# Decoder block: the third norm moved from GpSimd to ACT, x1's low parts from GpSimd to VectorE

## The edit

The third norm of sequence i - 1 is applied by two ACT activations (Identity, with scale and bias) between two pieces of the third head's key work. VectorE's `ln_finish(i - 1, 2)`, which gives it its bias, moves from behind `et_lo_parts(i, 2, 2)` to behind `key_sum(i, 2)`. The four low parts of x1 are subtracted by VectorE: the first inside the run of the first norm's applications, the second behind `m_lo_part(i, 2)`, the others in `linear` at s = 5 and s = 8.

```diff
@@ ACT
+            def x3_norm(i):
+                act.wait_ge(ln_nmr[2], i)
+                for t in range(CT_):
+                    activation(x2[:, t, :], x2[:, t, :], ACT.Identity, bias=nmr[:, 2, t:t + 1],
+                               scale=rstd[:, 2, t:t + 1]).then_inc(ln_done[2], 1)
@@ ACT heads
                 exp_keys(i, 2, [3])
+                if ffn:
+                    x3_norm(i)
                 et_hi_parts(i, 2, 2)
@@ GpSimd linear
-                    if s == 8:
-                        x1_split_lo(i, 3)
@@ GpSimd heads
                 root(i, 0)
-                if ffn:
-                    x3_norm(i, 0)
-                x1_split_lo(i, 0)
-                if ffn:
-                    x3_norm(i, 1)
-                x1_split_lo(i, 1)
                 q_normed(i, 0)
                 q_normed(i, 1)
-                x1_split_lo(i, 2)
@@ VectorE
+            def x1_split_lo(i, c):
+                dve.wait_ge(x1_hi, i * CH + c + 1)
+                v.tensor_tensor(c_part[:, LO, :, c * 512:(c + 1) * 512], xa[:, :, c * 512:(c + 1) * 512],
+                                c_part[:, HI, :, c * 512:(c + 1) * 512].bitcast(F32), ALU.subtract).then_inc(x1_lo, 1)
@@ VectorE linear
                     if s == 3:
                         m_lo_part(i, 3)
+                    if s in (5, 8):
+                        x1_split_lo(i, 2 if s == 5 else 3)
@@ VectorE heads
                 key_sum(i, 2)
+                if ffn:
+                    ln_finish(i - 1, 2)
                 residual(i, 3)
...
                 et_lo_parts(i, 2, 2)
-                if ffn:
-                    ln_finish(i - 1, 2)
                 ln_finish(i, 0)
                 for c in range(CH):
                     for t in range(CT_):
                         ln_apply(xa, 0, t, slice(c * 512, (c + 1) * 512))
                     if c == 0:
                         et_lo_parts(i, 2, 3)
+                    elif c == 1:
+                        x1_split_lo(i, 0)
                     elif c == 2:
                         et_lo_parts(i, 3, 0)
...
                 m_lo_part(i, 2)
+                x1_split_lo(i, 1)
                 q_factors(i, 1)
```

More of the change, by code:

```diff
@@ L232, in build @@
         gate_order = sem("gate_order")
-        x3_begun = sem("x3_begun")
+        x2_normed = sem("x2_normed")
         a_summed, mean_ready = sem("a_summed"), sem("mean_ready")
@@ L929, in xv_make @@
                     tt(xv[:, h % 2, t, :], xa[:, t, cols], vb[:, cols], ALU.mult).then_inc(xv_made, 1)
[L931 to L934, removed]
             def root(r, which):
@@ L945, in q_normed @@
                    ALU.mult).then_inc(q_norm, 1)
[L947 to L952, removed]
             def linear(i, nxt):
```

## The program it belongs to

```python
x = _layernorm(x + attn(x, bv_q, bv_k, bv_v))           # causal tanh-like attention, 4 heads of 512
x = _layernorm(x + xattn(x, ctx, ctx, Wq, Wk, Wv, Wo, bo, g))  # linear attention over the 256 rows
x = _layernorm(x + ffn(x, router_w, A, B))              # 4 low-rank experts, top 2
# xattn: q, k, v = projections of the 256 rows to 512, 8 heads of 64
#   qh = softmax(qh over the head's 64) * 64**-0.5 ; kh = softmax(kh over the 2048 columns)
#   context = kh @ vh^T ; out = Wo @ (context^T @ qh) + bo ; out / norm(out) * g * sqrt(256)
```

## Baseline

| | |
|---|---|
| median of 3 runs | 2640.33 us (2638.0 to 2640.78) |
| profiled execution, its time and span | 2637.93 us, 2636.2 us |
| PE busy | 2444.9 us, 93% |
| DVE busy | 2009.7 us, 76% |
| ACT busy | 1423.7 us, 54% |
| POOL busy | 1090.3 us, 41% |
| chain that ended last, by engine | PE 63%, DVE 17%, ACT 9%, issue 8%, POOL 1% |

### One profiled run, no edit

One profiled execution on the slowest core, in us unless ns is written; L12 is line 12 of the kernel. 1 busy time (PEld: TensorE's weight loads), 2 busy tenths in 40 slices (PEclk: granted clock), 3 DMA queues, 4 the chain that ended last, 5 costly groups with the idle time before them and its releaser, 6 DMA issues.

```text
span 2636.2 us, 50347 instructions
## 1 busy us (share of the span) xinstructions
PE 2444.9 (93%) x15300; PEld 2094.0 (79%) x15300; DVE 2009.7 (76%) x4446; ACT 1423.7 (54%) x4722; POOL 1090.3 (41%) x865
## 2 busy tenths in 40 slices
PE   4999999999999999999999999999999999999996
PEld 3887887878878787787878878788787887878785
DVE  6687877777787877877878787777878778778775
ACT  2373754737457383663736547374473735638363
POOL 4161542625336163452625426253362534526241
PEclk7999999999999999999999999999999999999997
DMA  5120211202112121121202212021120211211000
GB/s 194 41 81 17 89 73 65 89 25 78 69 65 89 46 76 49 65 97 65 78 21 81 81 65 89 15 83 73 65 89 37 77 57 65 89 73 63 35 34 33
DMA packets 51404, 176.33 MB, mean 67 GB/s; under 512 B 5024, under 2 KB 5152, under 8 KB 46752
## 3 DMA queue, kind: packets, MB, share of 16 engines
q1 hardware_dynamic: 51104, 172.70, 17.3%
HBM read 139.13 MB, written 33.55 MB: 66 GB/s over the span
## 4 chain that ended last, share of the span: by engine, by line
PE 63%; DVE 17%; ACT 9%; issue 8%; POOL 1%; DMA 0%; ACTq 0%; DVEq 0%; SPq 0%; POOLq 0%
PE bank L354 14%; PE bank L356 13%; PE bank L355 13%; PE bank L365 6%; PE bank L376 6%; PE bank L398 3%; ACT e_buf L746 3%; PE bank L492 2%; PE bank L518 2%; DVE xa L1188 2%; PE bank L548 2%; DVE e_buf L1265 1%; DVE qmin L1256 1%; DVE t_part L1138 1%; DVE xd L1081 1%
## 5 line engine op out<-in xcount | busy, mean ns | idle before, releaser
L746 ACT ACTIVATE e_buf<-bank,qmin 128x64 f32<-128x64 f32 x1024 | 311.7, 333 | 159.8 <-DVE e_buf L1265 159.6
L354 PE MATMUL bank<-ct_part,t_part 128*128 128x256 f32 x1024 | 315.8, 308 | 40.2 <-DVE t_part L1138 39.1
L354 PE MATMUL bank<-m_part,t_part 128*128 128x256 f32 x1024 | 313.3, 306 | 31.9 <-DVE t_part L1315 31.2
L944 POOL TENSOR_TENSOR e_buf<-e_buf,qrden 128x512 f32<-128x512 f32 x256 | 270.4, 1059 | 127.2 <-DVE qrden L1280 120.1
L698 ACT ACTIVATE t_part<-bank 128x512 fp32r<-128x512 f32 x256 | 149.8, 599 | 302.5 <-PE bank L356 281.5
L355 PE MATMUL bank<-ct_part,t_part 128*128 128x256 f32 x1024 | 295.2, 288 | 0.0
L356 PE MATMUL bank<-ct_part,t_part 128*128 128x256 f32 x1024 | 294.8, 288 | 0.0
L356 PE MATMUL bank<-m_part,t_part 128*128 128x256 f32 x1024 | 288.9, 282 | 0.0
L355 PE MATMUL bank<-m_part,t_part 128*128 128x256 f32 x1024 | 288.8, 282 | 0.0
L1138 DVE TENSOR_TENSOR t_part<-bank,t_part 128x512 fp32r<-128x512 f32 x256 | 173.3, 689 | 135.0 <-ACT t_part L698 133.7
L939 POOL TENSOR_TENSOR rstd<-ve,minus_half 128x2 f32<-128x2 f32 x48 | 33.1, 690 | 572.6 <-DVE ve L1179 572.6
(11 more groups left out here) (153 smaller groups left out, 7238.9 us busy)
## 6 DMA issues: line engine op xcount, KB each, us to landing
xt_buf<-in_xt SPq DMA_DIRECT2D x64, 512.0 KB, 4.7
raw<-in_ctx SPq DMA_DIRECT2D x64, 512.0 KB, 5.8
xa<-in_x SPq DMA_DIRECT2D x64, 512.0 KB, 3.9
raw<-in_ctxt SPq DMA_DIRECT2D x64, 512.0 KB, 3.8
out<-x SPq DMA_DIRECT2D x32, 1024.0 KB, 4.0
vb<-in_bv_v SPq DMA_DIRECT2D x1, 1024.0 KB, 8.0
x<-in_bt SPq DMA_DIRECT2D x1, 1024.0 KB, 8.8
x<-in_art SPq DMA_DIRECT2D x1, 544.0 KB, 8.6
```

The lines of the kernel that those rows point to most:

```text
L354: mm(dst, stat(HI), mov(HI), start=first, stop=False)
L746: one = activation(e_buf[:, o + h * LD:o + (h + 1) * LD], bank("q", s)[:, h * LD:(h + 1) * LD], ACT.Exp, bias=qmin[:, s % 2, h:h + 1], sca ...
L944: tt(v, v, qrden[:, n % 2, :].unsqueeze(2).to_broadcast([P, LH, LD]), ALU.mult).then_inc(q_norm, 1)
```

## Expected

TensorE was taken to stall twice a round on key low parts that VectorE makes late. A net 0.7 us over 15 rounds, about 11 us, with the other low parts' delays returned or counted as nothing, made 2640 into 2630 us, between 2606 and 2646.

## Measured

About level: a run takes 0.23% more time than it did.

Over 9 runs the changed kernel took 2645.06 us (median, 2640.88 to 2648.53) against 2638.95 us for the kernel before in 9 runs of the same sessions: a ratio of 1.0023, 95% interval 1.0013 to 1.0033. That is 6 us slower, where 11 us faster was forecast; it lies at the upper end of the range.

What follows compares the result with a forecast made beforehand.

Steps and rivals of the forecast that it cites:

- GpSimd's third norm and low parts slow VectorE's norm applications from 4.3 to 8.7 us a round.: First norm on VectorE: eight applications take 8.7 us beside GpSimd's work instead of 4.3; the change empties GpSimd there.
- ACT's gap of 6.05 us holds two norms of about 2.05 us.: ACT, idle 6.05 us ahead of its key copy: two norms come to 4.1 us and fit.
- The first stall vanishes and the second grows, net 0.7 us a round.: TensorE's waits for key low parts before the linear stage, 1.3 and 2.5 us a round: net gain 0.7 us.
- The second low part's 1.2 us of delay is returned, because the last M low part runs free.: Query chain: 1.2 us delay returned when the fourth M low part runs free, 0.42 us instead of 1.61.
- the loss as a possibility: Second and third low parts both paid in full: each round loses 2.4 less 0.7 us, ending near 2666 us.
- it took the wait for ACT as given: First low part, ahead of key low part (3,0), waits for ACT's high part, ending at 1394.2 whatever VectorE saves.

## Review

### Why the prediction was wrong

The main cause of the measured outcome: the first x1 low part, put on VectorE ahead of the key low part for which TensorE waits, waits 1.84 us for ACT's high part and then takes 1.23 us, and so brings back the TensorE stall that the third norm's move to ACT removes. With the norm's move alone the kernel took 2572.7 us instead of 2638; with that move and only this low part on VectorE 2628.8 us; with the whole change but this low part behind the key low part 2583 us instead of 2645. The gain of 65 us was there and was spent, 56 to 62 us on this place and 16 to 19 us on the place of the second low part.

The forecast was a gain of 0.7 us a round, 11 us in all, at the keys alone, with nothing lost behind them. At the keys it was right. Two things turned it into a loss. The second low part, put at nothing, took the 0.8 us of every loop round back, 12 us in 15 rounds: with it put behind the third query minimum the kernel took 2626.2 us, 12 us less than before. And the first sequence and three rounds with more of the slower clock, for which the forecast had no term, cost 3.9 and 4.6 us in the profiles. That 2626.2 us lies so near the forecast of 2630 is in part luck, since the clock's falls changed in that kernel too.

Point by point:

- *GpSimd's third norm and low parts slow VectorE's norm applications from 4.3 to 8.7 us a round.* Right. The mean of one fell from 1,120 to 541 ns. Beside a GpSimd subtraction of 2.39 us two of them took 3.06 us instead of 1.00, and beside GpSimd's two third norms (4.24 us) 4.41 us: in both cases VectorE's pair ended 0.3 us behind GpSimd's operation. The Trainium skill, "SBUF — State Buffer", section "Who interferes with whom", says that a VectorE instruction in a two-port mode and a GpSimd instruction exclude each other for a whole instruction; the traces agree.
- *ACT's gap of 6.05 us holds two norms of about 2.05 us.* Right: the two took 4.09 us, and the key copy behind them still waited 1.20 us for TensorE.
- *The first stall vanishes and the second grows, net 0.7 us a round.* Right for the rounds of the loop that it was worked out from: 1.3 and 2.5 us became 3.3 us, and TensorE's work gained 1.6 us at the first and lost 0.8 us at the second, 0.8 us in all. It was taken from one such round and multiplied by 15. The first sequence has no third norm ahead of it; there TensorE had waited 0.8 us before, and the new place made it 3.3 us. TensorE's later work of that sequence started 4.7 us behind instead of 0.8. The prediction had no term for it.
- *The second low part's 1.2 us of delay is returned, because the last M low part runs free.* This is the step that failed: it was put at nothing and cost 0.8 us a loop round, as much as the keys gave. The M low part did run free, 0.41 us instead of 1.61, but TensorE was waiting for other things behind the delay: for the mask `cx` (24.7 us in all instead of 6.9), which set its work back by 1.1 us a round; some 0.3 us of that came back later in the query stage. Put behind the third query minimum, the second low part cost nothing that can be seen, and the whole change took 2626.2 instead of 2645.1 us. The prediction had named the loss as a possibility and asked for both the second and third to be paid; the third cost nothing.
- *The clock was not in the sum.* Behind the stall TensorE's granted clock fell from 2.4 to 1.2 GHz, a mean of 0.86 over 12 us or up to 1.7 us of work. Before, it fell in 13 of the 15 loop rounds, and not in the first sequence or in loop rounds 1 and 9; after, it fell in all 16, and in round 2 for longer (0.79 instead of 0.86). The changed kernel lost 1.4, 1.8 and 1.4 us in rounds 1, 2 and 9, and next to nothing in the other twelve.

Added up in the profiles: 0.8 us until the first sequence's stall, 3.9 us at it (the longer stall and the clock behind it), 4.6 us in the three rounds where the clock fell anew or for longer, and about nothing in the other twelve, where 0.8 us gained and 0.8 us lost cancel: 9.3 us, where the profiled spans differ by 9.0 and the medians by 6.

The forecast also left the larger gain unseen: it took the wait for ACT as given and priced the new place of the first low part only against the old stall, 0.7 us, and not against what the third norm's move alone would have reached, 65 us.

### What to carry to other kernels

When two moves come in one change, cost each alone, and then ask of every operation put on a newly freed engine what it must wait for and who waits behind it: 1.2 us of subtraction cost 56 us over 16 rounds because it stood, with its own wait for a third engine, ahead of the piece that TensorE needed. An operation whose result has slack belongs behind the one whose result is awaited. Count a relief as returned only if it ends the wait that ends last, and work the first round out apart from the loop's.

### What the runs showed of the hardware that was not expected

A stall of TensorE costs more than its length. Two kernels that differ by the stall of 3.3 us a round (53.5 us in all, against 16.3) differ by 56 and 62 us, and in the faster ones the granted clock stays at 1.00 throughout the loop. The fall does not follow from the stall's length alone. In the kernel with the whole change but the second low part moved back, three rounds with the same stall and the same TensorE busy time had:

```profile
1386.00:1398.00 12.00, 8.66 (x69) 8.14 (x68) 7.21 (x15) 5.36 (x19) 0.00 (x0) 1.00 0.44 174
1228.00:1240.00 12.00, 8.65 (x56) 8.07 (x55) 6.77 (x14) 3.81 (x14) 0.00 (x0) 0.86 0.31 125
1068.00:1080.00 12.00, 8.65 (x69) 8.13 (x68) 7.63 (x17) 5.33 (x16) 0.00 (x0) 1.00 0.44 178
```

In this one kernel the clock's price can be read by itself. A round in which the clock did not fall took 158.0 us and one in which it fell 159.5 us: 1.5 us. In the last five rounds it fell for longer (mean 0.79 over 16 us, where a single fall makes 0.89), and they took 160.5 us, as long as a round of the kernel before. There the clock took back all that the better place of the second low part had given:

```profile
1226.00:1242.00 16.00, 12.65 (x84) 11.81 (x83) 8.92 (x20) 7.49 (x21) 0.35 (x1) 0.89 0.34 134
2346.00:2362.00 16.00, 12.66 (x74) 11.67 (x73) 8.68 (x18) 5.64 (x16) 1.04 (x1) 0.79 0.24 97
```

Kernels with such a stall also scatter more: 7.7 us over 9 runs for the changed kernel and 11.5 us over 5 for this one, against 1.4 us over 4 for the kernel with both low parts moved. The five times of this one go with its mean granted clock over the whole run: 2619.7 us at 0.983, 2625.4 at 0.980, 2626.2 at 0.978, 2628.5 at 0.977 and 2631.2 at 0.976. No run held the clock fixed to show that it is the cause. The Trainium skill, "TensorE: Matmul & The Clock Gate", Part 1, gives 1.2 and 2.4 GHz as the idle and the busy state of TensorE's clock, and says that the same kernel can differ from run to run in how many matmuls run at the slower one at its start; the traces agree on the two states (the granted clock was 1.00 in most stretches and 0.50 from 1398 to 1400 us of the kernel before), and the five runs show a difference from run to run, though not where in the run it arises.
